# Where pair products are added in a DLRM interaction kernel, and the order of its first loads

**Profiler page.** The page is one execution under the profiler, slowest core; times in us unless marked ns, Lnnn a source line. Parts: engine busy times, 40 slices in busy tenths (PEclk is TensorE's granted clock), DMA queues, the critical chain, the costliest instruction groups (busy, mean ns, idle before and its releaser), DMA issues.

```text
span 1260.9 us, 15190 instructions
## 1 busy us (share of the span) xinstructions
PE 1220.4 (97%) x6072; PEld 427.1 (34%) x6072; DVE 947.4 (75%) x872; ACT 84.6 (7%) x137; POOL 747.9 (59%) x751
## 2 busy tenths in 40 slices
PE   2899999999999999999999999999999999999999
PEld 0333333333333333333333333333333333333333
DVE  4477789888746689889864678998884568899960
ACT  0100000000100100000100100000010010000001
POOL 6777677666735656666664465666674465644420
DMA  4333389989955779998965579998995487998840
GB/s 128 94 96 96 84 195 225 257 187 218 213 118 115 169 171 220 212 200 195 224 158 128 134 173 200 217 203 195 207 211 132 106 178 176 205 211 187 187 104 1
DMA packets 76208, 212.11 MB, mean 168 GB/s; under 512 B 20030, under 2 KB 20414, under 8 KB 62186
## 3 DMA queue, kind: packets, MB, share of 16 engines
q0 software_dynamic: 35664, 134.79, 54.9%
q1 hardware_dynamic: 39818, 75.18, 18.8%
q10 hardware_dynamic: 656, 1.16, 0.3%
HBM read 77.88 MB, written 0.01 MB: 62 GB/s over the span
## 4 chain that ended last, share of the span: by engine, by line
PE 92%; DMA 4%; DVE 2%; SPq 1%; issue 1%; ACT 1%; DVEq 0%
PE u L621 52%; PE z_ps L647 20%; PE x_ps L658 6%; PE x_ps L587 4%; DMA w_sb<-in_w_chunks 3%; PE u L616 3%; PE u L658 2%; PE x_ps L664 2%; DVE prod L562 1%; PE x_ps L600 1%; PE u L623 1%; DMA four<-in_ones_four 1%; PE u L718 1%; ACT q_sb L471 0%; PE x_ps L670 0%
## 5 line engine op out<-in xcount | busy, mean ns | idle before, releaser
L562 DVE TENSOR_TENSOR prod<-u,emb_t 128x1024 f32<-128x1024 f32 x720 | 834.2, 1217 | 199.4 <-PE u L623 197.9
L621 PE MATMUL u<-q_sb,w_sb 64*128 64x512 f32 x1520 | 729.8, 609 | 12.9 <-ACT q_sb L471 6.9
L623 PE MATMUL u<-q_sb,w_sb 64*128 64x512 f32 x1520 | 730.4, 609 | 0.0
L434 POOL DMA_INDIRECT nat<-in_tbl,ids_sb x624 | 609.0, 976 | 193.4 <-issue 188.8
L621 PEld LDWEIGHTS u<-q_sb,w_sb 64*128 64x128 f32 x1520 | 258.6, 186 | 423.1 <-issue 246.0
L647 PE MATMUL z_ps<-prod,four 128*32 128x512 f32 x1952 | 272.1, 600 | 1.5 <-DVE prod L573 1.5
L623 PEld LDWEIGHTS u<-q_sb,w_sb 64*128 64x128 f32 x1520 | 258.5, 186 | 0.0
L451 POOL DMA_DIRECT2D prod<-prod x109 | 106.0, 973 | 240.6 <-DVE prod L562 231.4
L647 PEld LDWEIGHTS z_ps<-prod,four 128*32 128x32 f32 x1952 | 52.7, 108 | 170.2 <-issue 100.4
L471 ACT ACTIVATE q_sb<-x_ps 128x512 f32<-128x512 f32 x80 | 47.9, 599 | 625.8 <-PE x_ps L587 562.5
L658 PE MATMUL x_ps<-z_t,w_sb 128*128 128x512 f32 x168 | 78.5, 607 | 0.0
(11 more groups left out here) (27 smaller groups left out, 182.2 us busy)
## 6 DMA issues: line engine op xcount, KB each, us to landing
prod<-prod POOLq DMA_DIRECT2D x109, 1024.0 KB, 9.2
w_sb<-in_w_chunks SPq DMA_DIRECT2D x160, 320.0 KB
emb_t<-q_sb SPq DMA_DIRECT2D x288, 64.0 KB
nat<-in_tbl,ids_sb POOLq DMA_INDIRECT x624
w_sb<-in_w SPq DMA_DIRECT2D x7, 256.0 KB
h<-in_tbl ACTq DMA_DIRECT2D x4, 250.0 KB
w_sb<-in_ids_first SPq DMA_DIRECT2D x4, 250.0 KB
w_sb<-in_w SPq DMA_DIRECT2D x1, 512.0 KB
```

The lines of the kernel that those rows point to most:

```text
L434: nc.gpsimd.indirect_dma_start(out=nat[:, g % NAT_SLOTS, b, f, :], out_offset=None, in_=tables[2 * p + f], in_offset=bass.IndirectOffsetOn ...
L562: nc.vector.tensor_tensor(prod[:, slot, :, :], u[:, j % U_SLOTS, :, :], emb_t[:, g, half:half + 1, :].to_broadcast([P, 2, QB]), ALU.mult). ...
L621: nc.tensor.matmul(u[:, j % U_SLOTS, 0, :], w[0:E, :], q_sb[0:E, q_slot(t, p), :], start=True, stop=True)
L623: nc.tensor.matmul(u[:, j % U_SLOTS, 1, :], w[E:P, :], q_sb[E:P, q_slot(t, p), :], start=True, stop=True).then_inc(u_ready, 1)
```

**Timings so far.**

- median of 3 runs: 1260.8 us (1260.41 to 1264.96)
- profiled execution, its own time: 1262.73 us
- its span in the trace: 1260.9 us
- granted TensorE clock, mean: 1.00 of full speed
- TensorE busy: 1220.4 us, 97%
- VectorE busy: 947.4 us, 75%
- GpSimd busy: 747.9 us, 59%
- ScalarE busy: 84.6 us, 7%

**Task.**

```python
e = jnp.stack([tbl_0[ids[:, 0]], ..., tbl_39[ids[:, 39]]], axis=1)       # 2048 x 40 x 64
z = jnp.einsum('bie,fie,bif->bi', e[:, rowidx], L0_rec_param, e[:, colidx])   # 2048 x 780
h = jnp.concatenate([z, dense_ctx], axis=1)
h = jnp.maximum(h @ W_top1 + b_top1, 0.0)
h = jnp.maximum(h @ W_top2 + b_top2, 0.0)
y = h @ W_top3
```

**Patch.** Five things. The constants `ident`, `two` and `four` are loaded behind the first chunk of `w`, and TensorE waits for them ahead of the first gathered pair instead of ahead of everything; the rest of the ids is loaded at job 8. The ids are broadcast to 128 partitions rather than 125 (into `z_t` rather than `w1_sb`), and each small table is loaded in two parts, of 112 and of 13 partitions. `w1` is loaded from job 12 on, one block each three jobs, rather than from job 110, each four. In quarters 1 to 3 the six rounds of groups 1 to 3 are added by VectorE, each right before the product of a job with a first-layer piece; four of them were added by a transfer before, two not at all. In all quarters transfers add from group 4 (job 32): in quarter 0 that is six more rounds (three in group 4, three in group 5; groups up to 5 had none there), in the others one more (all four rounds of group 4). The number of sums' matmuls falls by four in 15 rounds. The positions of gathers and of sums are as before.

```diff
+PICK_PART = 112
-W1_POSITION = 110
+W1_POSITION = 12
...
     first, jobs, _ = ROUNDS[r]
-    if jobs != 4 or t == 0 and first < START[6] or t == QUARTERS - 1 and first >= JOBS - 13:
+    if jobs != 4 or t == 0 and first < START[4] or t == QUARTERS - 1 and first >= JOBS - 13:
         return None
+    if t > 0 and first < START[4]:
+        return "vector"
+    if t > 0 and first < START[5]:
+        return "dma"
     i = [m for m in range(len(ROUNDS)) if ROUNDS[m][1] == 4].index(r)
     if i % 3 == 2:
         return "pool" if t == QUARTERS - 1 and first > START[7] - 3 else None
...
+def place_vector_additions():
+    pieces = [h1_position(0, m, part) - JOBS for m in range(H1 // P) for part in range(2)]
+    out = {}
+    for t, r in FOLD_VECTOR:
+        at = min(n for n in pieces if n > ROUND_JOBS[t, r][-1] and (t, n) not in out)
+        out[t, at] = r
+    return out
...
-        ids_spread = w1_sb[0:PICK_ROWS, 0:2 * PICKED, :].bitcast(I32)
+        ids_spread = z_t[:, 0:2 * PICKED, :].bitcast(I32)
...
-            sp.dma_start(pick_rows_sb[:], pick_rows).then_inc(pick_rows_loaded, DMA)
             for i in range(2 * PICKED):
-                sp.dma_start(ids_spread[:, i, :], ids_first[i:i + 1, :].to_broadcast([PICK_ROWS, QB])
+                sp.dma_start(ids_spread[:, i, :], ids_first[i:i + 1, :].to_broadcast([P, QB])
                              ).then_inc(ids_spread_loaded[i], DMA)
+            load_w(0)
             sp.dma_start(ident[:], identity).then_inc(consts_loaded, DMA)
             sp.dma_start(two[:], ones_two).then_inc(consts_loaded, DMA)
             sp.dma_start(four[:], ones_four).then_inc(consts_loaded, DMA)
-            for g in range(W_SLOTS):
+            for g in range(1, W_SLOTS):
                 load_w(g)
-            sp.dma_start(ids_sb[:, 1:, :], ids[:, 1:, :]).then_inc(ids_rest_loaded, DMA)
...
+                if j == START[2]:
+                    sp.dma_start(ids_sb[:, 1:, :], ids[:, 1:, :]).then_inc(ids_rest_loaded, DMA)
-                if W1_POSITION <= j < W1_POSITION + 4 * KT and (j - W1_POSITION) % 4 == 0:
+                if W1_POSITION <= j < W1_POSITION + 3 * KT and (j - W1_POSITION) % 3 == 0:
...
+            act.dma_start(pick_rows_sb[:], pick_rows).then_inc(pick_rows_loaded, DMA)
             for i in range(2 * PICKED):
-                act.dma_start(small[:, i, :, :].rearrange("p k e -> p (k e)"),
-                              tables[i].rearrange("(p k) e -> p (k e)", k=PICKS)).then_inc(small_loaded[i], DMA)
+                table = tables[i].rearrange("(p k) e -> p (k e)", k=PICKS)
+                for rows in (slice(0, PICK_PART), slice(PICK_PART, PICK_ROWS)):
+                    act.dma_start(small[rows, i, :, :].rearrange("p k e -> p (k e)"), table[rows, :]
+                                  ).then_inc(small_loaded[i], DMA)
...
+                if (t, n) in VECTOR_ADDS:
+                    fold = t, VECTOR_ADDS[t, n]
+                    low, high = (PROD_SLOT[t * JOBS + m] for m in ROUND_JOBS[fold][:2])
+                    dve.wait_ge(prod_ready, t * JOBS + ROUND_JOBS[fold][-1] + 1)
+                    nc.vector.tensor_tensor(prod[:, low:low + 2, :, :], prod[:, low:low + 2, :, :],
+                                            prod[:, high:high + 2, :, :], ALU.add).then_inc(vector_folded, 1)
...
+                if g == PICKED:
+                    pe.wait_ge(consts_loaded, 3 * DMA)
...
+                    elif (t, r) in FOLD_VECTOR:
+                        pe.wait_ge(vector_folded, FOLD_VECTOR[t, r] + 1)
...
-            pe.wait_ge(consts_loaded, 3 * DMA)
```

More of the change, by code:

```diff
@@ L172 @@
 ROUND_END = {(t, jobs[-1]): r for (t, r), jobs in ROUND_JOBS.items() if len(jobs) == 4}
-FOLD_DMA, FOLD_POOL = {}, {}
+FOLD_DMA, FOLD_POOL, FOLD_VECTOR = {}, {}, {}
 for _t, _n in sorted(ROUND_END):
@@ L179 @@
         FOLD_POOL[_t, _r] = len(FOLD_POOL)
+    elif added_by(_t, _r) == "vector":
+        FOLD_VECTOR[_t, _r] = len(FOLD_VECTOR)
 def place_products():
@@ L245, in y_position @@
     return (t + 1) * JOBS + 56
+def place_vector_additions():
[5 more added lines that the diff above has]
+    return out
+VECTOR_ADDS = place_vector_additions()
 def build(nc, tables, ids, ids_first, pick_rows, w_chunks, w1, b1, w2, b2, w3, dense_t, identity, ones_two, ones_four, out):
@@ L279, in build @@
         pick_rows_sb = sb("pick_rows_sb", [PICK_ROWS, PICKS])
-        small = h1[0:PICK_ROWS, :, :].rearrange("p f (k e) -> p f k e", e=E)
-        ids_spread = w1_sb[0:PICK_ROWS, 0:2 * PICKED, :].bitcast(I32)
+        small = h1[0:PICK_ROWS, 0:2 * PICKED, :].rearrange("p f (k e) -> p f k e", e=E)
+        ids_spread = z_t[:, 0:2 * PICKED, :].bitcast(I32)
         picks = prod[0:PICK_ROWS, PROD_SLOTS - PICKED * PICKS:, :, :]
@@ L307, in build @@
         pool_folded = sem("pool_folded")
+        vector_folded = sem("vector_folded")
         summed = sem("summed")
@@ L407, in _ @@
                     spread_pair(t, p)
-                if W1_POSITION <= j < W1_POSITION + 4 * KT and (j - W1_POSITION) % 4 == 0:
-                    k = (j - W1_POSITION) // 4
-                    if k == 0:
-                        sp.wait_ge(picked, 2 * PICKED * PICKS)
+                if j == START[2]:
+                    sp.dma_start(ids_sb[:, 1:, :], ids[:, 1:, :]).then_inc(ids_rest_loaded, DMA)
+                if W1_POSITION <= j < W1_POSITION + 3 * KT and (j - W1_POSITION) % 3 == 0:
+                    k = (j - W1_POSITION) // 3
                     sp.dma_start(w1_sb[:, k, :], w1[:, k, :]).then_inc(mlp_weights_loaded, DMA)
-                if j == W1_POSITION + 4 * KT:
+                if j == W1_POSITION + 3 * KT:
                     sp.dma_start(w2_sb[:], w2).then_inc(mlp_weights_loaded, DMA)
@@ L544, in _ @@
                             dve.wait_ge(ids_spread_loaded[2 * p + f], DMA)
-                        nc.vector.tensor_scalar(picks[:, p * PICKS + k, f, :], ids_spread[:, 2 * p + f, :],
+                        nc.vector.tensor_scalar(picks[:, p * PICKS + k, f, :], ids_spread[0:PICK_ROWS, 2 * p + f, :],
                                                 pick_rows_sb[:, k:k + 1], None, ALU.is_equal).then_inc(picked, 1)
@@ L595, in pick_pair @@
                 for f in range(2):
-                    pe.wait_ge(small_loaded[2 * p + f], DMA)
+                    pe.wait_ge(small_loaded[2 * p + f], 2 * DMA)
                 for k in range(PICKS):
```

**Forecast.** The prediction took TensorE, busy 97% of the span, to bound the kernel; +20 us in quarter 0, -7 later and -3 from `w1` gave +10, so 1271 us, range 1260 to 1281, slower at 0.73.

**Outcome.** Slower: a run takes 1.3% more time than it did.

The changed kernel takes 1280.58 us in the median of 4 runs, the one before 1262.88 us in the median of 4. One of the changed kernel's runs was disturbed (2454.57 us): the median of its other three is 1278.66 us (1277.45 to 1282.5), and by these three its time is 1.0128 times that of the kernel before, 95% interval 1.008 to 1.0176. The experiments are set against 1278.66 us. The difference is small, 1.3%, but its interval lies above 1. The profiled execution has a span of 1276.9 us against 1260.9.

The account below looks back on a forecast made before the run.

Parts of the forecast that it names:

- Quarter 0: Net effect of the change in the first quarter: 20 us later, from TensorE stalling at the sum after job 47.
- The sum that waits: Sum after job 47 in quarter 0: first new transfer lands at 136 to 139 us, 22 to 25 us late.
- The step that failed: Other five early rounds of quarter 0: save 4 us, but a six-job lag hardly covers a transfer, so net nothing.
- The quicker start: Start of the kernel: constants and wider first loads let TensorE start several us earlier, but that gain goes into the stall.
- Nine rounds with half the sum in quarters 1 to 3: Quarters 1 to 3: nine rounds at about 0.8 us saved each give about 7 us.
- `w1` leaving the crowded stretch: Loads of `w1` moved out of the crowded stretch: 3 us saved.

**Why the prediction was right, and where its terms were off.**

The forecast was slower by 10 us, at 1271 us with a range of 1260 to 1281; the kernel became slower by 15.8 us (a median of 1278.66, of three runs, against 1262.88), near the top of that range, and by 16.0 us in the profiled spans (1276.9 against 1260.9).

The main cause is the one that was forecast: GpSimd runs its program in order, and in quarter 0 its 96 gathers of pairs 2 to 13 stand in front of the new transfers, the six that add products of jobs 32 to 65 before TensorE sums them. In the changed kernel the last gather starts at 124.42 us and the first transfer issues at 125.36, with no idle time between, so the products that it adds were there; TensorE waits 23.1 us ahead of the sum that needs it. Taking these six transfers out of the changed kernel gave 1256.95 us, 21.7 us less, and 0.65% faster than the kernel before (interval 0.37% to 0.93%); putting them alone into the kernel before gave 1290.44 us with a wait of 23.9 us. Moving 16 of the gathers behind that point cut the wait to 2.6 us and the time to 1269.67 us; the rest of the loss stayed, as TensorE's waits for two later transfers grew from 6.0 to 11.3 us.

Term by term. ScalarE copies each pair of fields (0 to 19 in a quarter) once TensorE has transposed it, and the start of the same copy in both kernels gives the lateness of the changed one:

- Quarter 0, forecast 20 us later; measured 25.4 (pair 17: 248.01 against 222.62). The sum that waits was put at 22 to 25 us late, or 4 us less if early gathers ran faster; they did (the last one starts 4.2 us earlier than before), and the sum came 18.6 us late. With the new transfers alone, and the old start, it came 23.1 us late. This step was right.
- The step that failed: the other five of quarter 0's six new rounds (a round is four jobs' products, summed together) were to net nothing: their saving of 4 us was set against waits, because the sum stands only six jobs behind its last product, which hardly covers a transfer. They cost more. From the stalled sum's 18.6 us the lateness rose to 25.9 us by pair 13. Two further waits for transfers took 3.9 and 2.2 us. TensorE also ran near half its clock for 6.4 us after the long wait (the records of one line 0.85 us apart instead of 0.43) and for 3.3 and 4.8 us after the other two: by the granted clocks of 0.56, 0.55 and 0.64 that is some 6 us lost, an estimate. Five additions of 0.87 us saved 4.4. Together that makes 7.7 us, where 7.3 were measured. The clock was not in the sum at all. A transfer takes 9.0 us from issue to landing in the median, and TensorE needs the first one for jobs 50 to 65 about 5 us after its issue (146.83 to 151.84 us), so the six jobs didn't cover it.
- The Trainium skill's page "TensorE: Matmul & The Clock Gate" (Part 1) says that an idle TensorE drops to an effective 1.2 GHz and that activity brings 2.4 GHz back. The trace agrees: a granted clock of 0.50 through the wait, 0.56 in the 6.4 us behind it, and 1.00 from there to the next wait. Not every wait costs this: with 16 gathers moved, the clock was 1.00 behind a wait of 3.43 us.
- The quicker start was said to go into the stall; it did. Most of it was gone before the stall: TensorE is 15.1 us ahead at the first pair, 10.3 at pair 10 and 5.5 at pair 11, because it catches up with the gathers, which take 1.25 us each from the same GpSimd program. Without the new transfers, the lead of 14.3 us is a lag of 1.1 us at pair 11; there one early gather took 8.80 us to issue, which the changed kernel's profiled execution did not have.
- Nine rounds with half the sum in quarters 1 to 3, forecast 7 us; measured 6.6 (22.46 us late when quarter 1 begins, 15.91 at the last pair); the three other runs that keep these rounds made up 5.5, 8.0 and 8.4. A sum with an addition holds TensorE for 0.99 us against 1.86, 0.87 us saved. With the new transfers alone in the kernel before, the lateness doesn't fall there at all. VectorE's 18 additions take 2.29 us each, and no wait of TensorE names one.
- `w1` leaving the crowded stretch, forecast 3 us; the 2.9 us appeared (25.39 to 22.46 between pairs 17 and 18), as the one wait of 2.9 us for a chunk of `w` went away, but the reason is not settled. The kernel before with the new transfers alone lost that wait as well, with `w1` at its old place; and the changed kernel with `w1` back at job 110 fell back 1.9 us there and had made that up by the end. The forecast gave no row for this term, and that it came to 3 is in part luck.

The sum of the measured terms is 25.4, less 2.9, less 6.6: 15.9 us, the lateness at the last pair, which they must add up to since all are read off the same two traces. The forecast had 20, less 3, less 7: it was short in quarter 0 alone.

**What to carry to other kernels.**

Before a transfer is given to an engine that already has a long run of issues in its program, count what stands in front of it: here 96 gathers at 1.25 us put it at 125 us, whatever its data does. Each of the three waits for a transfer cost TensorE its length and some half-speed work behind it, so a saving of 0.87 us a sum pays only where the lag covers the transfer's 9 us. And a faster start helps only as far as the next supply that limits: here the gathers, which took 9.6 of 15.1 us of lead by pair 11.

**What the runs showed of the hardware that was not expected.**

Issuing one gather takes 0.94 to 1.07 us almost always, with 0.30 us between two, but while the first loads run a single one can take 4.84 us (the kernel before), 4.44 us (that kernel with the new transfers alone), 8.80 us (the changed kernel without the new transfers, and the one with `w1` at its old place) or 9.59 us (the one with gathers moved); in the changed kernel's own profile seven in a row took 1.28 us instead. Since GpSimd works in order, that shifts every later gather. The changed kernel's DMA engines are fuller then: busy tenths in 40 slices from 5 to 20 us, first of the kernel before, then of the changed one.

```profile
DMA  3339932339974567394553646877999999999995
```

```profile
DMA  9999999999999999999999999661000300040054
```

Why one execution has the long gather and another doesn't stays open; no run was made on it. The wider first loads are the likely reason for the fuller DMA engines, since a load over 128 partitions replaces one over 125; no run changed them alone. The Trainium skill's page "DMA: Bandwidth & Descriptors" (section "Why a DMA increments its semaphore by 16 and not by 1") says that a DMA uses the largest number of engines up to 16 that divides the slowest dimension of both its sides, here the partitions, by which 125 would use 5 and 128 all 16. The rows above agree: about three tenths of the engines busy in the first slices before, nine tenths or more after.
